# Two routed layers with group norms: one matmul for the second norm, two transposes of x1, the second layer's bias added on GpSimd

## The chip, the cores and the metric

One Trainium2 chip, all 8 cores, each with its own eighth of the tokens as its output. The metric is the device time in microseconds of the slowest core. Each core reads all of x, because the group norms need sums over whole images, and computes the output of one of the eight 128-token tiles of each image.

## The reference, cut to what matters

```python
# x: (32, 32, 32, 192) float32: 32 images of 1024 tokens, 192 channels; 32 groups of 6 channels
def _gn(v, G=32, eps=1e-05):      # mean and variance over all tokens of an image and 6 channels
    ...
    return ((g - m) / jnp.sqrt(s + eps)).reshape(v.shape)

def lif_multistep(x):             # over the leading axis, here the 32 images, in order
    def step(v, xt):
        v = v + (xt - (v - V_RESET)) / TAU      # TAU 2, V_RESET 0: v = (v + xt) / 2
        s = heaviside(v - V_TH)                 # V_TH 1
        v = V_RESET * s_d + v * (1.0 - s_d)     # v is dropped where it fired
        return (v, s)
    ...
# _L0: router over 4 experts, softmax, best 2 of 4, gelu(x W1e + b1e) weighted, times W2e, + b2e
x = x + _L0_conv_ref(_gn(x), ...)
# _L1: h = x W1 + b1 (768); s1 = lif(h); y = s1 W2 + b2 (192); s2 = lif(y)
x = x + _L1_conv_ref(_gn(x), ...)
```

## The kernel before, in words

The images go through a pipeline of iterations, i from -2, each cut into nine slots (0 to 8). Every engine runs its own program over the same iterations and slots, in the order in which the code issues; semaphores tie them. In iteration i an image is at four stages: image i + 2 has its first group norm (batch statistics on VectorE, averages over a group by a small matmul, the inverse root on GpSimd), image i goes through the first matmuls of the experts (`fc1`, TensorE; gelu on ScalarE; routing weights on VectorE; `mix` on GpSimd), image i - 1 through transposes, `fc2` and the residual sum x1 (L819, VectorE, four pairs of tiles, in slots 5 to 8), and image i - 2 has its second group norm and joins the spiking layer.

The second group norm needs sums of x1 and of its squares, per channel group, over all tokens. GpSimd adds the eight tiles of x1 to two (`sums_of_tiles`, L998 and L1001), ScalarE squares them, VectorE reduces both (L705, L710) into `sums2` of 2 halves x 2 kinds x 32 groups for each of 128 partitions. `group_norm2` (L396) multiplies with a matrix of ones, which sums over partitions: two matmuls of 64 columns, one for each half, accumulated in PSUM. `pick_groups2` (L716) multiplies with a mask that holds, for each channel's partition, a one-hot of its group, `means2` (L724) reduces; then follow the square, the variance (L728, L732, L737) and GpSimd's root (L971, L973). The half of `sums2` for the values of half 1 is zero.

`own_transposes` turns tile 0 of x1 (192 channels) so that channels lie on partitions: channels 0 to 127 in one block of PSUM (L405), and in the next block channels 64 to 191 (L406), over whose first 64 partitions a third transpose (L407) writes channels 128 to 191. So the tail of 64 channels stands twice, and the second copy is used for the rounding residue of float32r in `low` (L744), so that one matmul covers the tail's high and low parts.

The spiking layer goes by pairs of images (the last two alone). For a pair `lif1` runs in the even iteration (slots 1, 3, 4), the chains over 768 channels on VectorE (L828, L836, L837) from slot 4 of it to slot 0 of the next, `lif2` in the odd iteration (slots 0, 4), and the second layer's potentials u2 and spikes on VectorE in slots 1 and 6 of it. `second_carry` (L845, VectorE) makes v2/2 + b2/2, where b2/2 was made once by ScalarE (L507); `second_potentials` (L851) adds the matmul's sum, `second_spikes` makes v2 and the result, which SyncE stores. The table `plan` says in which slot each piece stands; at the end other slots hold (`LAST_PLACES`), with two groups of warm-up matmuls of 128 x 128 ones (L456) between.

The first group norm's averages lie in the same PSUM bank as `fc2`'s odd pairs (`gn1_out` in `f2_ps[1]`). `read_groups1` (L684) copies them to SBUF and signals gn1_read; `fc2` of an odd pair waits for gn1_read. The mean square (L689), the variance (L693) and its bound (L698) are made from the copy in slots 7 and 8.

GpSimd's program of an iteration i is: root of the second norm for image i - 2, `mix` for image i (eight of L987), sums of tiles for image i - 1, root of the first norm for image i + 2.

## Time and profile before

| | us |
|---|---|
| runs | 576.67, 628.64, 574.81 (median 576.67) |
| profiled execution, device time | 573.29 |
| its span on the slowest core (core 1) | 571.4 |
| spans of the other cores | 568.4 to 570.6 |
| granted TensorE clock, mean | 0.988 to 0.991 |

Busy share of the span on core 1: TensorE 97%, VectorE 90%, ScalarE 64%, GpSimd 56%. The span goes from the first to the last instruction; 1.9 us of the device time lie around it. A matmul's duration in the timeline is modelled and overlaps its neighbours, so what a matmul costs TensorE is read from the start of one to the start of the next. A float32 matmul shows as two passes, a transpose as one. A period of the order is two images, some 33.2 us.

### The profile page before, as it was taken

What the parts mean: (1) busy time and instruction counts of PE and PEld (TensorE: products, weight loads), DVE (VectorE), ACT (ScalarE), POOL (GpSimd) and SP (SyncE); (2) the same over time, 40 slices, a digit from 0 to 9 for tenths busy, and PEclk for the clock granted to TensorE, in tenths of its full rate; (3) what the DMA queues carried; (4) which work ended last, traced back from release to release, by engine and by line L of the source; (5) the groups of instructions that cost most, each with busy time, mean ns of one, the idle gap of its engine ahead of it and who ended that gap; (6) DMA issues with size and microseconds to landing.
All of it is one profiled execution on the core that took longest, in us unless ns stands there. A gap on an engine that the chain in (4) does not pass through costs nothing.

```text
span 571.4 us, 12333 instructions; the slowest of 8 cores (568.4 to 571.4 us)
## 1 busy us (share of the span) xinstructions
PE 554.4 (97%) x3850; PEld 543.6 (95%) x3850; DVE 516.2 (90%) x1699; ACT 368.2 (64%) x929; POOL 317.4 (56%) x496
## 2 busy tenths in 40 slices
PE   7998999999999999999999999999999999999995
PEld 6888999999999999999999999999999999999895
DVE  4777699999999999999999999999999999979776
ACT  2578775757767675766767576776757677674641
POOL 4357664566755455675545567654556765455620
PEclk8999899999999999999999999999999999999998
DMA  8933133434133343413234331323434232121000
GB/s 193 290 116 111 39 109 112 124 112 123 42 105 94 111 126 112 125 48 108 83 111 126 112 124 60 104 75 111 124 112 126 77 91 72 56 70 64 9 8 21
DMA packets 15852, 56.18 MB, mean 98 GB/s; under 512 B 2759, under 2 KB 8268, under 8 KB 12812
## 3 DMA queue, kind: packets, MB, share of 16 engines
q1 hardware_dynamic: 15788, 55.40, 32.8%
q8 instruction: 31, 0.51, 0.4%
q14 instruction: 33, 0.27, 0.2%
HBM read 52.25 MB, written 3.15 MB: 97 GB/s over the span
## 4 chain that ended last, share of the span: by engine, by line
PE 91%; issue 4%; DVE 1%; ACT 1%; POOL 1%; POOLq 1%; DVEq 0%
PE f_ps L385 16%; PE f_ps L386 15%; PE f_ps L345 14%; PE f_ps L347 14%; PE lif_ps L431 9%; PE lif_ps L449 8%; PE t_ps L371 5%; PE t_ps L372 5%; PE misc_ps L396 2%; PE f_ps L431 2%; PE misc_ps L405 1%; PE misc_ps L406 1%; PE misc_ps L407 1%; POOL mixed L987 1%; POOLq L947 1%
## 5 line engine op out<-in xcount | busy, mean ns | idle before, releaser
L987 POOL TENSOR_TENSOR mixed<-gelu,mixed 128x192 f32<-128x192 f32 x256 | 138.4, 573 | 19.8 <-DVE mixed L806 19.8
L345 PE MATMUL f_ps<-fc_w,xT 96*128 96x196 f32 x512 | 128.1, 331 | 3.7 <-ACT gelu L521 3.7
L385 PE MATMUL f_ps<-fc_main,hT_main 128*128 128x192 f32 x512 | 129.1, 333 | 0.7 <-DVE x L819 0.3
L971 POOL TENSOR_TENSOR rstd<-var,minus_half 128x2 f32<-128x2 f32 x32 | 22.4, 700 | 190.0 <-DVE var L737 190.0
L347 PE MATMUL f_ps<-fc_w,xT 97*128 97x196 f32 x512 | 127.6, 330 | 0.0
L386 PE MATMUL f_ps<-fc_tail,hT_tail 68*128 68x192 f32 x512 | 125.2, 325 | 0.0
L345 PEld LDWEIGHTS f_ps<-fc_w,xT 96*128 96x128 f32 x512 | 89.4, 190 | 4.6 <-ACT gelu L521 4.6
L347 PEld LDWEIGHTS f_ps<-fc_w,xT 97*128 97x128 f32 x512 | 91.5, 190 | 0.0
L386 PEld LDWEIGHTS f_ps<-fc_tail,hT_tail 68*128 68x128 f32 x512 | 90.4, 190 | 0.0
L385 PEld LDWEIGHTS f_ps<-fc_main,hT_main 128*128 128x128 f32 x512 | 83.7, 190 | 4.0 <-issue 3.4
L819 DVE TENSOR_TENSOR x<-f_ps,xs 128x384 f32<-128x384 f32 x128 | 70.3, 549 | 18.1 <-PE f_ps L386 18.1
L663 DVE BATCH_NORM_STATS2 bn<-xT 96x6 f32<-96x512 f32 x128 | 79.9, 675 | 6.8 <-DMA xT<-x_cols 6.8
L998 POOL TENSOR_TENSOR halves<-x 128x384 f32<-128x384 f32 x64 | 76.9, 1219 | 4.2 <-DVE x L819 4.1
L526 ACT ACTIVATE xT<-xT,shift,rstd 96x1024 f32<-96x1024 f32 x62 | 76.9, 1241 | 0.0
L554 ACT ACTIVATE squares<-x 128x768 f32<-128x768 f32 x64 | 54.1, 845 | 28.3 <-DVE x L819 28.0
L520 ACT ACTIVATE logits<-f_ps 128x8 f32<-128x8 f32 x128 | 22.3, 174 | 76.4 <-PE f_ps L347 73.9
L371 PE MATMUL t_ps<-ident,mixed 128*128 128x128 f32 x256 | 61.8, 274 | 0.3 <-POOL mixed L987 0.3
L521 ACT ACTIVATE gelu<-f_ps 128x384 f32<-128x384 f32 x128 | 61.9, 485 | 0.0
L372 PE MATMUL t_ps<-ident,mixed 128*68 128x128 f32 x256 | 61.5, 273 | 0.0
L705 DVE TENSOR_REDUCE sums<-squares 128x32 f32<-128x768 f32 x64 | 59.1, 944 | 0.5
L545 ACT ACTIVATE hT_main<-t_ps 128x256 f32<-128x256 f32 x128 | 48.7, 381 | 14.1 <-PE t_ps L372 13.9
L449 PE MATMUL lif_ps<-w_parts,spikes 128*128 128x192 f32 x384 | 51.9, 285 | 3.0 <-DVE spikes L837 3.0
(106 smaller groups left out, 1135.9 us busy)
## 6 DMA issues: line engine op xcount, KB each, us to landing
xs<-x_rows SPq DMA_DIRECT2D x32, 768.0 KB, 6.0
xT<-x_cols SPq DMA_DIRECT2D x31, 768.0 KB, 8.2
out<-result SPq DMA_DIRECT2D x32, 96.0 KB, 5.9
xT<-x_cols SPq DMA_DIRECT2D x2, 384.0 KB, 6.0
w_raw<-w_t SPq DMA_DIRECT2D x1, 576.0 KB, 16.6
u<-w_t SPq DMA_DIRECT2D x1, 384.0 KB, 14.6
u<-w_t SPq DMA_DIRECT2D x2, 192.0 KB, 15.8
fc_w<-fc_cat SPq DMA_DIRECT2D x2, 73.5 KB
```

Source lines behind the costliest of these rows:

```text
L345: nc.tensor.matmul(f1_out[p % 2][:, a, :], cols[0:CUT, 0, tile], fc1_w[0:CUT, 0, :], start=True, stop=False)
L347: last = nc.tensor.matmul(f1_out[p % 2][:, a, :], cols[:, 1, tile], fc1_w[:, 1, :], start=False, stop=True)
L371: nc.tensor.transpose(bank[:, P * a:P * a + P], tile[:, 0:P], ident[:])
L372: last = nc.tensor.transpose(bank[0:TAIL + E, 2 * P + P * a:2 * P + P * a + P], tile[:, P:CE], ident[:])
L385: nc.tensor.matmul(f2_out[p % 2][:, a, :], hT_main[:, tile], fc2_main[:], start=True, stop=False)
L386: last = nc.tensor.matmul(f2_out[p % 2][:, a, :], hT_tail[:, tile], fc2_tail[:], start=False, stop=True)
L449: last = nc.tensor.matmul(lif_ps[:, 0:C], spikes[:, m, n, :], w2_parts[:, m, part, :], start=m == 0 and part == 0, stop=m == M - 1 and par ...
L526: last = nc.scalar.activation(place, place, ACT.Identity, bias=shift1[:, g:g + 1], scale=rstd1[:, g:g + 1])
L663: last = nc.vector.bn_stats(bn1[:, g, h, :], cols[0:CUT, g, half])
L819: nc.vector.tensor_tensor(x1[:, tiles, :], f2_out[p % 2], xs[t % ROW_RING][:, tiles, :], ALU.add)\
L987: last = nc.gpsimd.tensor_tensor(mixed[i % 2][:, j, 0:C].rearrange("p (e u) -> p e u", e=E), gelu[i % 2][:, j, :].rearrange("p (e u) -> p ...
L998: nc.gpsimd.tensor_tensor(halves[:, 2 * h:2 * h + 2, :], x1[:, PAIRS * h:PAIRS * h + 2, :], x1[:, PAIRS * h + 2:PAIRS * h + 4, :], ALU.add)
```

## The change

Four edits. The second norm's matmul takes both halves of `sums2` at once (128 columns, one matmul instead of two), and the halves are added later, by a pick over 256 elements in place of 128 and a reduce over two axes. The third transpose leaves; the tail stands once in partitions 64 to 127, with channels 64 to 127 below it, the mask is laid out to fit, and `low` reads partitions 64 to 127 and writes the residue to partitions 0 to 63. The second layer's carry becomes v2 + b2 on GpSimd (`second_carry`), halved when VectorE makes u2; ScalarE's halving of b2 leaves; GpSimd makes each carry one image ahead, after the v2 of the image before. The first norm's mean square and variance are read straight from PSUM in slot 6 (only the means are copied), and gn1_read is signalled by the variance.

```diff
...
-        half_b2 = sb("half_b2", [P, C])
+        b2_rows = sb("b2_rows", [P, C])
...
@@ -392,10 +394,8 @@
                 pe.wait_ge(sums_ready, t + 1)

                 pe.wait_ge(x1T_ready, t + 1)
-                for h in range(2):
-                    last = nc.tensor.matmul(misc_ps[:, 0:2 * GROUPS], ones[:],
-                                            sums2[:, h, :, :].rearrange("p k g -> p (k g)"), start=h == 0, stop=h == 1)
-                last.then_inc(gn2_done, 1)
+                nc.tensor.matmul(misc_ps[:, 0:4 * GROUPS], ones[:], sums2[:].rearrange("p h k g -> p (h k g)"),
+                                 start=True, stop=True).then_inc(gn2_done, 1)

             def own_transposes(t):
                 pe.wait_ge(x1_ready, PAIRS * t + 1)
@@ -403,8 +403,7 @@
                 if t >= 1:
                     pe.wait_ge(gn2_read, t)
                 nc.tensor.transpose(misc_ps[:, 0:P], x1[:, 0, 0:P], ident[:])
-                nc.tensor.transpose(misc_ps[:, P:2 * P], x1[:, 0, C - P:C], ident[:])
-                nc.tensor.transpose(misc_ps[0:TAIL, P:2 * P], x1[:, 0, P:C], ident[:]).then_inc(x1T_written, 1)
+                nc.tensor.transpose(misc_ps[:, P:2 * P], x1[:, 0, C - P:C], ident[:]).then_inc(x1T_written, 1)

             def lif1(q, unit):
                 first, count = groups[q]
@@ -504,7 +503,6 @@
                     nc.scalar.activation(w1_hi[:], w1_raw, ACT.Identity)
                     nc.scalar.activation(w1_tail_hi[:], w1_tail_raw, ACT.Identity).then_inc(weights_hi, 1)
                 elif part == 1:
-                    nc.scalar.activation(half_b2[:], half_b2[:], ACT.Identity, scale=0.5)
                     nc.scalar.activation(w2_raw, w2_raw, ACT.Identity, scale=0.5).then_inc(halved, 1)
                 else:
                     act.wait_ge(halved, 1)
@@ -681,20 +679,21 @@
                 dve.wait_ge(gn1_done, i + 1)

                 dve.wait_ge(rstd1_ready, i)
-                nc.vector.tensor_copy(gstat1[:], gn1_out.rearrange("p (g k) -> p g k", g=2))\
-                    .then_inc(gn1_read, 1)
-
-            def mean_square1(i):
-                dve.wait_ge(gn1_read, i + 1)
-                land("square1", nc.vector.tensor_tensor(square1[:], gstat1[:, :, 0], gstat1[:, :, 0], ALU.mult))
+                means = gn1_out.rearrange("p (g k) -> p g k", g=2)[:, :, 0]
+                land("gmean1", nc.vector.tensor_copy(gmean1[:], means))
+
+            def mean_square1():
+                need("gmean1")
+                means = gn1_out.rearrange("p (g k) -> p g k", g=2)[:, :, 0]
+                land("square1", nc.vector.tensor_tensor(square1[:], means, gmean1[:], ALU.mult))

             def minus_variance1():
                 need("square1")
-                land("var1", nc.vector.scalar_tensor_tensor(var1[:], gstat1[:, :, 1], -GN_EPS, square1[:], ALU.add,
-                                                            ALU.add))
-
-            def bounded_variance1():
-                need("var1")
+                nc.vector.scalar_tensor_tensor(var1[:], gn1_out.rearrange("p (g k) -> p g k", g=2)[:, :, 1], -GN_EPS,
+                                               square1[:], ALU.add, ALU.add).then_inc(gn1_read, 1)
+
+            def bounded_variance1(i):
+                dve.wait_ge(gn1_read, i + 1)
                 nc.vector.tensor_scalar(var1[:], var1[:], -1.0, GN_EPS, ALU.mult, ALU.max).then_inc(var1_ready, 1)

             def sums_of_squares(t, h):
@@ -712,16 +711,18 @@

             def pick_groups2(t):
                 dve.wait_ge(gn2_done, t + 1)
-                sums = misc_ps[:, 0:2 * GROUPS].rearrange("p (k g) -> p k g", k=2).unsqueeze(1)
-                nc.vector.tensor_tensor(picked2[:], sums.to_broadcast([P, 2, 2, GROUPS]),
-                                        gmask[:].unsqueeze(2).to_broadcast([P, 2, 2, GROUPS]), ALU.mult)\
+                sums = misc_ps[:, 0:4 * GROUPS].rearrange("p (k g) -> p k g", k=4).unsqueeze(1)
+                nc.vector.tensor_tensor(picked2[:].rearrange("p m h k g -> p m (h k) g"),
+                                        sums.to_broadcast([P, 2, 4, GROUPS]),
+                                        gmask[:].unsqueeze(2).to_broadcast([P, 2, 4, GROUPS]), ALU.mult)\
                     .then_inc(gn2_read, 1)

             def means2(t):
                 dve.wait_ge(gn2_read, t + 1)

                 dve.wait_ge(rstd2_ready, t)
-                land("stat2", nc.vector.tensor_reduce(stat2[:], picked2[:], AX.X, ALU.add))
+                land("stat2", nc.vector.tensor_reduce(stat2[:], picked2[:].rearrange("p m h k g -> p m k h g"),
+                                                       AX.XY, ALU.add))

             def mean_square2():
                 need("stat2")
@@ -741,8 +742,8 @@
                 dve.wait_ge(hi_ready, q + 1)
                 values = x1T[q % T_RING]
                 nc.vector.tensor_tensor(x1n_lo[:, cols], values[:, 0, cols], x1n[:, 0, cols].bitcast(F32), ALU.subtract)
-                nc.vector.tensor_tensor(x1n[TAIL:P, 1, cols], values[TAIL:P, 1, cols],
-                                        x1n[TAIL:P, 1, cols].bitcast(F32), ALU.subtract).then_inc(lo_ready, 1)
+                nc.vector.tensor_tensor(x1n[0:P - TAIL, 1, cols], values[P - TAIL:P, 1, cols],
+                                        x1n[P - TAIL:P, 1, cols].bitcast(F32), ALU.subtract).then_inc(lo_ready, 1)

             def compare_logits(i):

@@ -836,24 +837,17 @@
                 land(f"chain {h}", nc.vector.scalar_tensor_tensor(v, u, 1.0, u, ALU.is_lt, ALU.mult))
                 nc.vector.tensor_scalar(spikes[:, blocks, n, :], u, 1.0, None, ALU.is_ge).then_inc(chain_done, 1)

-            def second_carry(q, n):
-
-                need("v2")
-                if groups[q][0] + n == 0:
-
-                    dve.wait_ge(halved, 1)
-                land("carry2", nc.vector.scalar_tensor_tensor(carry2[:], v2[:], 0.5, half_b2[:], ALU.mult, ALU.add))
-
             def second_potentials(q, n):
                 t = groups[q][0] + n
-                need("carry2")
+                dve.wait_ge(carry2_ready, t + 1)
                 dve.wait_ge(lif2_done, t + 1)
-                nc.vector.tensor_tensor(u2[:], lif_ps[:, 0:C], carry2[:], ALU.add).then_inc(y_read, 1)
+                nc.vector.scalar_tensor_tensor(u2[:], carry2[:], 0.5, lif_ps[:, 0:C], ALU.mult, ALU.add)\
+                    .then_inc(y_read, 1)

             def second_spikes(q, n):
                 t = groups[q][0] + n
                 dve.wait_ge(y_read, t + 1)
-                land("v2", nc.vector.scalar_tensor_tensor(v2[:], u2[:], 1.0, u2[:], ALU.is_lt, ALU.mult))
+                nc.vector.scalar_tensor_tensor(v2[:], u2[:], 1.0, u2[:], ALU.is_lt, ALU.mult).then_inc(v2_ready, 1)
                 dve.wait_ge(own_kept, t + 1)
                 dve.wait_ge(stored[t % RES_RING], 16 * (t // RES_RING))
                 nc.vector.scalar_tensor_tensor(result[t % RES_RING][:], u2[:], 1.0, own_x1[:, t % OWN_RING, :],
@@ -870,8 +864,6 @@

                     seconds = plan["second"].get((i, slot), [])
                     chains = plan["chain"].get((i, slot), [])
-                    for piece in seconds:
-                        second_carry(*piece)
                     for piece in chains:
                         chain_potentials(*piece)
                     if slot >= 5 and added:
@@ -925,13 +917,10 @@
                     if norm:
                         if slot == 6:
                             read_groups1(i + 2)
+                            mean_square1()
+                            minus_variance1()
                         elif slot == 7:
-                            mean_square1(i + 2)
-                    if norm:
-                        if slot == 7:
-                            minus_variance1()
-                        elif slot == 8:
-                            bounded_variance1()
+                            bounded_variance1(i + 2)
                     for q in plan["low"].get((i, slot), []):
                         low(q)
                     if slot == 8 and added:
@@ -962,7 +951,7 @@
                 pool.wait_ge(xhat_ready, i)
                 nc.gpsimd.tensor_tensor(rstd1[:], var1[:], minus_half[0:CUT, :].to_broadcast([CUT, 2]), ALU.pow)
                 fence()
-                nc.gpsimd.tensor_tensor(shift1[:], gstat1[:, :, 0], rstd1[:], ALU.mult).then_inc(rstd1_ready, 1)
+                nc.gpsimd.tensor_tensor(shift1[:], gmean1[:], rstd1[:], ALU.mult).then_inc(rstd1_ready, 1)

             def inverse_root2(t):
                 pool.wait_ge(var2_ready, t + 1)
@@ -1001,13 +990,32 @@
                 nc.gpsimd.tensor_tensor(halves[:, 0:2, :], halves[:, 0:2, :], halves[:, 2:4, :], ALU.add)\
                     .then_inc(halves_ready, 1)

+            def second_carry(t):
+
+                if t == 0:
+                    pool.wait_ge(second_in, 16 * SECOND_LOADS)
+                else:
+                    pool.wait_ge(v2_ready, t)
+                nc.gpsimd.tensor_tensor(carry2[:], v2[:], b2_rows[:], ALU.add).then_inc(carry2_ready, 1)
+
+            def second_carries(i, slots):
+
+                for slot in slots:
+                    for q, n in plan["second"].get((i, slot), []):
+                        if groups[q][0] + n + 1 < T:
+                            second_carry(groups[q][0] + n + 1)
+
             for i in range(-2, ITERATIONS):
+                if i == 4:
+                    second_carry(0)
+                second_carries(i, range(0, 4))
                 if 0 <= i - 2 < T:
                     inverse_root2(i - 2)
                 if 0 <= i < T:
                     mix(i)
                 if 0 <= i - 1 < T:
                     sums_of_tiles(i - 1)
+                second_carries(i, range(4, SLOTS))
                 if i + 2 < T:
                     inverse_root1(i + 2)
                 if i in (2, 3):
@@ -1034,7 +1042,7 @@
     average = (-(group[:CUT, None] == group[None, :CUT]).astype(np.float32) / per_group).astype(np.float32)
     mask = np.zeros((2 * P, GROUPS), np.float32)
     mask[:C] = -(group[:, None] == np.arange(GROUPS)[None, :]).astype(np.float32) / (per_group * H * W)
-    mask[C:] = mask[P:C]
+    mask[P:] = mask[C - P:C].copy()
     shared = {
         "fc1_cat": np.concatenate([fc1_w.reshape(E * HID, C), router_w]).T,
         "fc1_b": fc1_b.reshape(1, E * HID),
```

TensorE at the second norm in the middle of the program, before (misc_ps takes the sums, t_ps the transposed tiles, lif_ps the spiking layer):

```order
L371 MATMUL t_ps<-ident,mixed 128x128
L372 MATMUL t_ps<-ident,mixed 68x128
L396 MATMUL misc_ps<-sums,ones 128x64 [waits x1T_ready,sums_ready]
L396 MATMUL misc_ps<-sums,ones 128x64
L431 MATMUL lif_ps<-x1n,w_hi 128x256 [waits u1_ready]
L431 MATMUL lif_ps<-x1n,w_lo 128x256
```

and now:

```order
L373 MATMUL t_ps<-ident,mixed 128x128
L374 MATMUL t_ps<-ident,mixed 68x128
L397 MATMUL misc_ps<-sums,ones 128x128 [waits x1T_ready,sums_ready]
L430 MATMUL lif_ps<-x1n,w_hi 128x256 [waits u1_ready]
L430 MATMUL lif_ps<-x1n,w_lo 128x256
```

One matmul of 128 columns stands in place of two of 64, at the same place and with the same waits.

VectorE in slots 6 to 8 of an odd iteration, before (x is x1, u is u2, v is v2, gstat the first norm's averages):

```order
L845 SCALAR_TENSOR_TENSOR carry<-v,half_b 128x192 [waits dve_landed]
L819 TENSOR_TENSOR x<-f_ps,xs 128x384 [waits fc2_done]
L851 TENSOR_TENSOR u<-lif_ps,carry 128x192 [waits lif2_done,dve_landed]
L684 COPY gstat<-f_ps 96x4 [waits rstd1_ready,gn1_done]
L856 SCALAR_TENSOR_TENSOR v<-u 128x192 [waits y_read]
L859 SCALAR_TENSOR_TENSOR result<-u,own_x 128x192 [waits stored1,own_kept]
L819 TENSOR_TENSOR x<-f_ps,xs 128x384 [waits fc2_done]
L689 TENSOR_TENSOR square<-gstat 96x2 [waits gn1_read]
L693 SCALAR_TENSOR_TENSOR var<-gstat,square 96x2 [waits dve_landed]
L819 TENSOR_TENSOR x<-f_ps,xs 128x384 [waits fc2_done]
L698 TENSOR_SCALAR var<-var 96x2 [waits dve_landed]
```

and now:

```order
L820 TENSOR_TENSOR x<-f_ps,xs 128x384 [waits fc2_done]
L844 SCALAR_TENSOR_TENSOR u<-carry,lif_ps 128x192 [waits lif2_done,carry2_ready]
L683 COPY gmean<-f_ps 96x2 [waits rstd1_ready,gn1_done]
L688 TENSOR_TENSOR square<-f_ps,gmean 96x2 [waits dve_landed]
L692 SCALAR_TENSOR_TENSOR var<-f_ps,square 96x2 [waits dve_landed]
L850 SCALAR_TENSOR_TENSOR v<-u 128x192 [waits y_read]
L853 SCALAR_TENSOR_TENSOR result<-u,own_x 128x192 [waits stored1,own_kept]
L820 TENSOR_TENSOR x<-f_ps,xs 128x384 [waits fc2_done]
L697 TENSOR_SCALAR var<-var 96x2 [waits gn1_read]
L820 TENSOR_TENSOR x<-f_ps,xs 128x384 [waits fc2_done]
```

The carry is gone, u2 waits for GpSimd's semaphore, and the square and the variance have moved from slot 7 up behind the copy, ahead of v2.

GpSimd from the sums of tiles to the end of an odd iteration, before:

```order
L987 TENSOR_TENSOR mixed<-gelu,mixed 128x192 x7
L998 TENSOR_TENSOR halves<-x 128x384 [waits x1_ready,sums_ready]
L998 TENSOR_TENSOR halves<-x 128x384 [waits x1_ready]
L1001 TENSOR_TENSOR halves<-halves 128x384
L963 TENSOR_TENSOR rstd<-var,minus_half 96x2 [waits xhat_ready,var1_ready]
L965 TENSOR_TENSOR shift<-gstat,rstd 96x2
```

and now, with the next iteration's first instruction:

```order
L987 TENSOR_TENSOR halves<-x 128x384 [waits x1_ready,sums_ready]
L987 TENSOR_TENSOR halves<-x 128x384 [waits x1_ready]
L990 TENSOR_TENSOR halves<-halves 128x384
L999 TENSOR_TENSOR carry<-v,b_rows 128x192 [waits v2_ready]
L952 TENSOR_TENSOR rstd<-var,minus_half 96x2 [waits xhat_ready,var1_ready]
L954 TENSOR_TENSOR shift<-gmean,rstd 96x2
L960 TENSOR_TENSOR rstd<-var,minus_half 128x2 [waits normed,var2_ready]
```

The carry stands behind the sums of tiles and ahead of the root of the first norm. The other carry of a pair stands at the head of the odd iteration, ahead of the root of the second norm.

## Rows read from the trace of the kernel before

**Rows 1.** The page, part 4: shares of the span, by engine and line.

```profile
PE f_ps L385 16%; PE f_ps L386 15%; PE f_ps L345 14%; PE f_ps L347 14%; PE lif_ps L431 9%; PE lif_ps L449 8%; PE t_ps L371 5%; PE t_ps L372 5%; PE misc_ps L396 2%; PE f_ps L431 2%; PE misc_ps L405 1%; PE misc_ps L406 1%; PE misc_ps L407 1%; POOL mixed L987 1%; POOLq L947 1%
```

**Rows 2.** Windows, one pair of images: busy us (instructions) of each engine, granted clock.

```profile
285.49:318.66 33.17, 33.17 (x234) 32.62 (x234) 32.02 (x107) 22.48 (x57) 19.40 (x31) 1.00 0.35 102
```

**Rows 3.** Waits from 90 to 520 us: total us, times, longest us.

```profile
POOL rstd L971 <- DVE var L737: 159.3, 26, 6.7
POOL mixed L987 <- DVE mixed L806: 8.8, 14, 0.7
DVE x L819 <- PE f_ps L386: 7.4, 14, 0.6
DVE sums L710 <- POOL halves L1001: 2.7, 13, 0.2
PE f_ps L385 <- DVE x L819: 0.3, 1, 0.3
```

**Rows 4.** Timeline of TensorE: start us, us, what.

```profile
282.57 0.27 PE L407 MATMUL misc_ps<-ident,x 128*64 128x128 f32 x1
282.68 0.49 PE L385 MATMUL f_ps<-fc_main,hT_main 128*128 128x192 f32 x2
...
291.54 0.56 PE L396 MATMUL misc_ps<-sums,ones 128*128 128x64 f32 x4
291.91 1.56 PE L449 MATMUL lif_ps<-w_parts,spikes 128*128 128x192 f32 x12
```

**Rows 5.** Timeline of TensorE near the end.

```profile
555.00 2.86 PE L456 MATMUL t_ps<-ones 128*128 128x128 f32 x24
...
557.62 0.31 PE L431 MATMUL f_ps<-x1n,w_hi 128*128 128x128 f32 x1
```

**Rows 6.** Groups by form, VectorE: count, busy us, mean ns, idle before.

```profile
L819 DVE TENSOR_TENSOR x<-f_ps,xs 128x384 f32<-128x384 f32 x128 | 70.3, 549 | 18.1 <-PE f_ps L386 18.1
L845 DVE SCALAR_TENSOR_TENSOR carry<-v,half_b 128x192 f32<-128x192 f32 x32 | 11.4, 355 | 0.0
L851 DVE TENSOR_TENSOR u<-lif_ps,carry 128x192 f32<-128x192 f32 x32 | 11.2, 351 | 3.3 <-PE lif_ps L449 2.8
L689 DVE TENSOR_TENSOR square<-gstat 96x2 f32<-96x2 f32 x32 | 13.3, 417 | 0.1
L693 DVE SCALAR_TENSOR_TENSOR var<-gstat,square 96x2 f32<-96x2 f32 x32 | 13.2, 413 | 1.1
L716 DVE TENSOR_TENSOR picked<-misc_ps,gmask 128x128 f32<-128x128 f32 x32 | 9.0, 282 | 0.3 <-PE misc_ps L396 0.3
L724 DVE TENSOR_REDUCE stat<-picked 128x4 f32<-128x128 f32 x32 | 7.4, 230 | 0.1
```

**Rows 7.** Timeline of VectorE, small steps that follow one another.

```profile
553.74 0.16 DVE L728 TENSOR_TENSOR square<-stat 128x2 f32<-128x2 f32 x1
553.93 0.16 DVE L732 SCALAR_TENSOR_TENSOR var<-stat,square 128x2 f32<-128x2 f32 x1
```

**Rows 8.** Timeline of VectorE and GpSimd near the end.

```profile
546.00 1.00 POOL L998 TENSOR_TENSOR halves<-x 128x384 f32<-128x384 f32 x1 [3.28 <-DVE x L819]
546.13 1.02 DVE L744 TENSOR_TENSOR x1n<-x1T,x1n 64x128 fp32r<-64x128 f32 x1
...
557.12 0.29 DVE L744 TENSOR_TENSOR x1n<-x1T,x1n 64x128 fp32r<-64x128 f32 x1
```

**Rows 9.** Source line 987, GpSimd: ns min/median/max.

```profile
L987 POOL TENSOR_TENSOR mixed<-gelu,mixed x256: 498/503/817, 24.4 to 531.6; 128x192 f32<-128x192 f32 x128
```

**Rows 10.** Timelines of VectorE and TensorE in one odd iteration.

```profile
298.04 0.15 DVE L684 COPY gstat<-f_ps 96x4 f32<-96x4 f32 x1
...
298.88 0.49 PE L385 MATMUL f_ps<-fc_main,hT_main 128*128 128x192 f32 x2
```

**Rows 11.** Timeline of VectorE in the last iterations.

```profile
548.06 0.35 DVE L845 SCALAR_TENSOR_TENSOR carry<-v,half_b 128x192 f32<-128x192 f32 x1
...
568.26 0.36 DVE L851 TENSOR_TENSOR u<-lif_ps,carry 128x192 f32<-128x192 f32 x1 [1.80 <-PE lif_ps L449]
```

More of the change, by code:

```diff
@@ L148, in spiking_moe_kernel @@
         stat1 = sb("stat1", [CUT, 2, 2])
-        gstat1 = sb("gstat1", [CUT, 2, 2])
+        gmean1 = sb("gmean1", [CUT, 2])
         square1 = sb("square1", [CUT, 2])
@@ L173, in spiking_moe_kernel @@
         sums2 = sb("sums2", [P, 2, 2, GROUPS])
-        picked2 = sb("picked2", [P, 2, 2, GROUPS])
+        picked2 = sb("picked2", [P, 2, 2, 2, GROUPS])
         stat2 = sb("stat2", [P, 2, 2])
@@ L264, in spiking_moe_kernel @@
         y_read = sem("y_read")
+        v2_ready = sem("v2_ready")
+        carry2_ready = sem("carry2_ready")
         result_ready = sem("result_ready")
@@ L312, in _ @@
                 (half_b1[:], b1.rearrange("(m p) -> p m", p=P)),
-                (half_b2[:], b2.rearrange("(a c) -> a c", a=1).to_broadcast([P, C])),
+                (b2_rows[:], b2.rearrange("(a c) -> a c", a=1).to_broadcast([P, C])),
             ):
```

## The prediction

> **What bounds the kernel now.** I read the chain that ended last first. TensorE's lines hold nearly all of it, and the small jobs that this change touches stand in it: L396 with 2.2% of 571.4 us, and L405 to L407 behind it [rows 1]. The windows say the same of one pair of images, the unit in which the order repeats: in 33.17 us TensorE was busy for all 33.17, VectorE for 32.02, ScalarE for 22.48, GpSimd for 19.40, at a granted clock of 1.00, the 2.4 GHz level [rows 2]. So TensorE sets the pace and VectorE is only 1.15 us a pair behind it. The waits between 90 and 520 us show how close the two run. VectorE's residual add (L819) waited for TensorE's L386 14 times, 7.4 us, so about 0.5 us a pair. VectorE's L710 waited for GpSimd's sum of tiles 13 times, 2.7 us, so 0.2 us a pair. GpSimd's mix waited for VectorE's L806 14 times, 8.8 us. TensorE waited for VectorE once, 0.3 us [rows 3]. The reader is to see two things: each matmul column saved on TensorE shortens the span, and a second loop (VectorE's variance, GpSimd's mix and sum of tiles, VectorE's L710, statistics, variance again) is hardly shorter.
>
> **TensorE, the third transpose.** L407 starts at 282.57 and the next matmul at 282.68, so one transpose costs 0.11 us of TensorE's time, whatever its modelled 0.27 us says [rows 4]. 32 images x 0.11 = 3.5 us. Nothing hides it, since TensorE is the bound.
>
> **TensorE, the norm's matmul.** Before, two float32 matmuls of 64 columns are four passes: from 291.54 to the next group at 291.91, 0.37 us [rows 4], or 0.092 us a pass. After, one of 128 columns is two passes. The nearest row is the warm-up: the same ones as weights, 128 columns, 24 passes from 555.00 to 557.62 [rows 5], 0.109 us a pass. Bounds: if passes of this kind cost nothing more for being wider, 2 x 0.092 = 0.18 us; if each must wait out twice a 64-column pass, 0.37 us. I take 2 x 0.109 = 0.22, since that row has the shape of the new one, and so 0.15 us saved, 32 x 0.15 = 4.8 us (0 to 6.1). With the transpose this is 8.3 us (3.5 to 9.6), in all images but those of the start and the last one.
>
> **VectorE.** Durations are from the groups [rows 6]. The carry (L845, 355 ns x 32) leaves. In its place u2 reads PSUM with one more factor; L851 at 351 ns is the row for it and I charge nothing (a scalar_tensor_tensor, L845, costs the same as that tensor_tensor). Instructions of VectorE overlap by some 0.08 us, so the carry is worth 0.27 us of its time per image. The pick (L716, 282 ns for 128 elements) and the reduce behind it (L724, 230 ns) now go over 256. The slope from L851 to L819, both with one operand in PSUM, is (549 - 351)/192 = 1.03 ns an element, so +0.13 us each, +0.26 us per image; bounds 0 and a doubling, 0.51. The first norm's L689 and L693 take 417 and 413 ns for 96x2 elements, although the same operations in the second norm follow one another at 0.19 us (553.74, 553.93) [rows 7]. The difference is GpSimd. L744 shows it more crudely: 1.02 us for 64x128 elements while L998 ran on GpSimd from 546.00 to 547.00, and 0.29 us at 557.12 for the same shape with GpSimd idle [rows 8]. After the change the mean square and the variance each read one operand from PSUM and one from SBUF, like L819, whose mean of 549 ns in the same company shows no such stretch [rows 6]. I take 0.2 us each in place of 0.41, with bounds of 0.15 (gain 0.5 us per image) and 0.41 (no gain). In sum VectorE does -0.27 + 0.26 - 0.42 = about -0.4 us per image. That is 31.2 us in a pair against TensorE's new 33.17 - 2 x 0.26 = 32.65. As a stretch of work VectorE stays second. L744's new form writes other partitions; it reads two SBUF operands as before, and I charge it as before (down to 0.29 us, 17 times, if the place mattered, none of it on the path).
>
> The Trainium skill, SBUF — State Buffer, section "SBUF: two separate sides", says that VectorE's second pair of SBUF ports is shared with GpSimd as an exclusive lock, for a whole instruction, between an operation with two SBUF inputs and a GpSimd one that reads SBUF. By that rule, the trace agrees (1.02 against 0.29 us), and the added GpSimd instruction speaks against this change: it is one more holder of the lock, 32 times.
>
> **GpSimd.** The added carry is a tensor_tensor of 128x192 with both operands in SBUF, as L987, whose minimum is 498 and median 503 ns [rows 9]. 32 x 0.5 = 16 us of GpSimd's time, which had 33.17 - 19.40 = 13.8 us idle in a pair [rows 2], most of it before L971 (159.3 us in 26 waits, up to 6.7) [rows 3]. One carry of a pair waits there for the v2 of slot 1; behind it are the second norm's root and the mix, which wait for a variance that VectorE makes only in slot 4. The other comes behind the last sum of tiles and ahead of the first norm's root for image i + 2, which is then 0.5 us late for a normalisation half an iteration away. Neither u2 waits: its carry is made at least half an iteration ahead. What the lock can cost: the first carry starts as VectorE does the result (two SBUF inputs), the second as it does sums and statistics of one input. So 0 to 0.3 us per pair (the result op held for one carry at the worst 0.5); I take 0.
>
> **The new wait.** gn1_read now falls behind three dependent instructions. L684 starts at 298.04; two steps of 0.19 and a last 0.15 us put the signal at about 298.6 [rows 7, 10]. TensorE's fc2 of pair 3 of the image, which needs that bank, began at 298.88 [rows 10] and will come 0.11 us earlier, 298.77. Margin 0.1 to 0.2 us: no wait, but if VectorE is 0.3 us later there, 0.15 us in each of 16 pairs, 2.4 us, with ScalarE's hT copies queued behind.
>
> **The second loop.** On it lie +0.26 x 2 of picks and reduces and one of two carries (-0.27): +0.25 us a pair. Relief at the lock for GpSimd's mix and sums, where L689 and L693 lay: 0 to 0.2 us per image. Its slack now is between the 0.2 us of L710 (where VectorE waits for GpSimd, so none) and the 0.5 us of L819. With TensorE 0.52 us faster the loop would be 0.5 + 0.25 - 0.2 (relief) - slack (0.4) = 0.15 us a pair over TensorE. 14 pairs x 0.15 = 2.1 us given back.
>
> **Ends.** In the last iterations VectorE's carry at 548.06 stood on the path, 0.26 us; the wider pick and reduce of the last image, in the same stretch, put as much back. The last carry is hidden before and after: VectorE sits idle 1.80 us ahead of u2 at 568.26 [rows 11]. One GpSimd carry there may hold up VectorE's L828 by up to 0.3 us. I take 0 for both ends.
>
> **The sum.** 8.3 - 2.1 = 6.2 us. The profiled execution took 573.29 us, 571.4 of them the span: 567.1. The runs shown beside it, 574.81 and 576.67 (the median), are 1.5 and 3.4 us above; the mean of the three is 574.9, which gives 568.7 for a run like these. That is my forecast: 1.1% faster, which is within 2%, and 2% is about what a measurement of this kernel can tell from no change.
>
> **The rivals.**
> A. Nothing is given back: the second loop has 0.4 us of slack a pair, TensorE stays the only bound, and with the pass at its lower price the whole 8.3 to 9.6 us is kept. For: VectorE loses 0.4 us per image of busy time, and L819's waits. Against: L710's waits. 574.9 - 8.9 = 566.0.
> B. The second loop sets the pace already: no slack, relief just pays for the picks. For: L710 waits on GpSimd in nearly every pair; TensorE's pace of 33.17 us has some 0.2 us of stretched gaps. Against: L819 waits for TensorE. Change about 0, at most -2: 573.9.
> C. It ends slower: the same loop without slack, and no relief at the lock, because L689 and L693 were short enough to slip between GpSimd's instructions. Then the 0.25 us a pair of wider picks less a carry adds in full, or 0.45 with the reduce doubled to 460 ns. 14 pairs x 0.25 to 0.45 = 3.5 to 6.3 us slower: 578.4 to 581.2. It decides if no step of that loop waits for TensorE now, so that its slack is nil; with 0.25 us of slack a pair it is level with before. Against: the 14 waits of L819, 7.4 us, where TensorE paces VectorE.
> D. The matmul saves nothing: a 128-column pass behind a fresh load of the ones costs as two of 64 (0.37 us in all). Then 3.5 us of TensorE's time, 0 to 2 of it given back: 572.4.
>
> **How the numbers follow.** Forecast (565.5 to 571.5 by itself) 0.45; A 0.22; B 0.15; C 0.06; D 0.12. The range takes A's lower end with the spread between the runs (574.9 - 9.6 = 565.3, less 1.3 for a run like the profiled one, 564.0) and B with the upper of the runs, 576.5; what is left out is most of C and a tenth of A. Over 2% faster needs 11.5 us, more than every term together: only A with a gain that no row shows, 0.06. Over 2% slower needs double C's worst: 0.03. Within 2%: 0.91.
>
> **What would show it.** Right: the norm's matmul takes 0.22 us from its start to the next group's; a pair of images takes 32.8 us (32.65 in A, 33.2 in B, over 33.4 in C); L688 and L692 at about 0.2 us; GpSimd's L999 at 0.5 us; L819's wait for TensorE shrinks and L709's for GpSimd grows; no wait of TensorE on L692. Wrong: TensorE busy under 99% in a pair (then B or C, and the releaser says which), or the two passes 0.3 us or more apart (D).

## The result, and the profile after

The changed kernel took 577.57 us (median of 22 runs) against 575.0 us of the kernel before beside it: ratio 1.0042, 95% interval 1.0031 to 1.0053. It is 0.4% slower, within 2%, and outside the range that was given (564.0 to 576.5). In its profiled execution the span of the slowest core was 576.1 us. Here and below a time is the median of all executions of a kernel, while a ratio leaves out the slow ones, in which cores ran at a lower granted clock.

The page, part 4, shares of the span in the chain that ended last, by engine and by line. The first rows of the kernel before were TensorE's [rows 1]:

```profile
PE 40%; DVE 24%; POOL 18%; issue 10%; POOLq 4%; ACT 4%; DVEq 1%
POOL mixed L976 12%; PE f_ps L347 8%; PE f_ps L349 8%; PE f_ps L387 6%; PE lif_ps L430 6%; PE f_ps L388 6%; DVE bn L661 4%; POOLq L936 4%; DVE x L820 3%; POOL halves L990 2%; POOL halves L987 2%; PE f_ps L430 2%; DVE spikes L838 2%; DVE denom_e L776 2%; DVE v L837 1%
```

TensorE's share has gone from 91% (its largest parts are in [rows 1]) to 40%, and GpSimd's mix is the longest single line.

Windows of one pair of images on core 0 (us, then busy us and instructions of each engine, granted clock): the changed kernel in the first fence, the kernel before in the second, as on core 1 in [rows 2].

```profile
280.00:313.40 33.40, 32.87 (x228) 32.02 (x227) 31.48 (x105) 22.37 (x58) 20.77 (x32) 1.00 0.34 101
```

```profile
280.00:313.20 33.20, 33.20 (x234) 32.62 (x234) 32.08 (x107) 22.47 (x57) 19.43 (x31) 1.00 0.34 102
```

A pair takes 0.2 us longer though TensorE has six instructions less, and TensorE, busy for 32.87 of 33.40 us (98.4%), now has visible gaps. The waits of the changed kernel, core 0, 90 to 520 us (total us, times, longest us), against [rows 3]:

```profile
DVE sums L709 <- POOL halves L990: 16.8, 25, 1.2
PE f_ps L387 <- DVE x L820: 4.8, 13, 0.4
DVE x L820 <- PE f_ps L388: 1.9, 11, 0.2
```

VectorE's wait for GpSimd's sum of tiles has grown from 2.7 to 16.8 us, TensorE waits for VectorE, and VectorE's wait for TensorE has shrunk from 7.4 to 1.9 us.

Groups by form of the changed kernel, core 1 (count, busy us, mean ns, idle before), against [rows 6] and [rows 9]:

```profile
L745 DVE TENSOR_TENSOR x1n<-x1T,x1n 64x256 fp32r<-64x256 f32 x15 | 16.9, 1126 | 0.2
L999 POOL TENSOR_TENSOR carry<-v,b_rows 128x192 f32<-128x192 f32 x32 | 19.9, 623 | 38.3 <-DVE v L850 38.3
L715 DVE TENSOR_TENSOR picked<-misc_ps,gmask 128x256 f32<-128x256 f32 x32 | 13.3, 415 | 0.1
L724 DVE TENSOR_REDUCE stat<-picked 128x4 f32<-128x256 f32 x32 | 11.6, 363 | 0.1
L692 DVE SCALAR_TENSOR_TENSOR var<-f_ps,square 96x2 f32<-96x2 f32 x32 | 5.0, 155 | 1.1
L688 DVE TENSOR_TENSOR square<-f_ps,gmean 96x2 f32<-96x2 f32 x32 | 5.0, 155 | 1.1
```

Pick and reduce (L715, L724) took 133 ns more each. The variance and mean square (L692, L688) fell from 413 and 417 to 155 ns. The carry on GpSimd took 623 ns, not 500. The residue (L745) was as slow as before, 1126 ns (1131 then).

TensorE at the norm's matmul in two iterations, core 1, against [rows 4]: start us, us.

```profile
279.71 0.39 PE L397 MATMUL misc_ps<-sums,ones 128*128 128x128 f32 x2
279.93 0.39 PE L430 MATMUL lif_ps<-x1n,w_hi 128*128 128x256 f32 x1
...
295.29 0.39 PE L397 MATMUL misc_ps<-sums,ones 128*128 128x128 f32 x2
295.43 1.56 PE L448 MATMUL lif_ps<-w_parts,spikes 128*128 128x192 f32 x12
```

0.22 us to the next group in the first, 0.14 in the second, where it was 0.37.

**The loop.** GpSimd's timeline over one pair on core 0, kernel before (start us, us, what, and the wait before it):

```profile
276.94 0.70 POOL L971 TENSOR_TENSOR rstd<-var,minus_half 128x2 f32<-128x2 f32 x1 [5.52 <-DVE var L737]
278.62 4.68 POOL L987 TENSOR_TENSOR mixed<-gelu,mixed 128x192 f32<-128x192 f32 x8 [0.65 <-DVE mixed L806]
283.27 2.55 POOL L998 TENSOR_TENSOR halves<-x 128x384 f32<-128x384 f32 x2
285.97 1.14 POOL L1001 TENSOR_TENSOR halves<-halves 128x384 f32<-128x384 f32 x1
294.95 0.70 POOL L971 TENSOR_TENSOR rstd<-var,minus_half 128x2 f32<-128x2 f32 x1 [6.74 <-DVE var L737]
295.97 4.15 POOL L987 TENSOR_TENSOR mixed<-gelu,mixed 128x192 f32<-128x192 f32 x8
...
302.62 1.00 POOL L1001 TENSOR_TENSOR halves<-halves 128x384 f32<-128x384 f32 x1
...
310.13 0.70 POOL L971 TENSOR_TENSOR rstd<-var,minus_half 128x2 f32<-128x2 f32 x1 [5.52 <-DVE var L737]
```

and changed kernel:

```profile
278.85 0.70 POOL L960 TENSOR_TENSOR rstd<-var,minus_half 128x2 f32<-128x2 f32 x1 [5.23 <-DVE var L738]
280.54 5.27 POOL L976 TENSOR_TENSOR mixed<-gelu,mixed 128x192 f32<-128x192 f32 x8 [0.65 <-DVE mixed L807]
285.77 2.45 POOL L987 TENSOR_TENSOR halves<-x 128x384 f32<-128x384 f32 x2
288.36 0.99 POOL L990 TENSOR_TENSOR halves<-halves 128x384 f32<-128x384 f32 x1
297.07 0.70 POOL L960 TENSOR_TENSOR rstd<-var,minus_half 128x2 f32<-128x2 f32 x1 [3.89 <-DVE var L738]
298.10 3.99 POOL L976 TENSOR_TENSOR mixed<-gelu,mixed 128x192 f32<-128x192 f32 x8
...
304.53 1.00 POOL L990 TENSOR_TENSOR halves<-halves 128x384 f32<-128x384 f32 x1
305.50 0.59 POOL L999 TENSOR_TENSOR carry<-v,b_rows 128x192 f32<-128x192 f32 x1
...
312.31 0.70 POOL L960 TENSOR_TENSOR rstd<-var,minus_half 128x2 f32<-128x2 f32 x1 [5.23 <-DVE var L738]
```

The reader is to follow one lap: root of the second norm (even iteration), mix, the end of the sum of tiles, root (odd iteration), mix, sums, root again. Every step starts where the one before it ends, or after a stretch of VectorE's work in between. The stretches, as differences of such rows (an end is a start plus its duration), core 0. The four columns on the right are kernels of the experiments further down:

| us | before | changed | norm's matmul alone | carry alone | all but the norm's matmul | all but the first norm |
|---|---|---|---|---|---|---|
| root, even, to mix | 1.68 | 1.69 | 1.70 | 1.70 | 1.69 | 1.69 |
| mix to end of sums, even | 8.49 | 8.81 | 8.49 | 8.47 | 8.48 | 8.51 |
| end of sums to root, odd | 7.84 | 7.72 | 8.11 | 7.44 | 7.44 | 7.71 |
| root, odd, to mix | 1.02 | 1.03 | 1.22 | 1.03 | 1.02 | 1.02 |
| mix to end of sums, odd | 7.65 | 7.43 | 7.42 | 7.51 | 7.44 | 7.51 |
| end of sums to root, even | 6.51 | 6.78 | 6.78 | 6.65 | 6.52 | 6.80 |
| a pair | 33.19 | 33.46 | 33.72 | 32.80 | 32.59 | 33.24 |

The change is the sum of four entries: +0.27 in the last stretch (wide pick and reduce), -0.12 in the third (+0.26 for them, -0.38 for the carry that left), +0.32 in the second and -0.22 in the fifth. (On cores 1 and 3 of the kernel before the fourth and fifth read 1.22 and 7.42, with nearly the same sum.) That makes +0.25 us a pair, and 14 pairs of it are 3.5 us. On cores of the same number and nearly the same mean clock (core 2, 568.9 before and 572.0 after) the difference was 3.1 us, and of the medians 2.6. The steady part holds it: its 13 whole pairs took 431.7 us before and 434.9 after, as medians of the eight cores of the profiled executions.

Why the second stretch grew is seen on VectorE, core 0. The kernel before first:

```profile
279.58 0.56 DVE L819 TENSOR_TENSOR x<-f_ps,xs 128x384 f32<-128x384 f32 x1 [0.57 <-PE f_ps L386]
...
283.25 0.55 DVE L836 SCALAR_TENSOR_TENSOR v<-u 128x384 f32<-128x384 f32 x1
...
287.14 0.55 DVE L710 TENSOR_REDUCE sums<-halves 128x32 f32<-128x384 f32 x1
...
288.41 0.34 DVE L845 SCALAR_TENSOR_TENSOR carry<-v,half_b 128x192 f32<-128x192 f32 x1
288.79 0.36 DVE L851 TENSOR_TENSOR u<-lif_ps,carry 128x192 f32<-128x192 f32 x1
```

and the changed kernel, with one row of GpSimd:

```profile
281.10 0.56 DVE L820 TENSOR_TENSOR x<-f_ps,xs 128x384 f32<-128x384 f32 x1 [0.18 <-PE f_ps L388]
...
284.70 0.54 DVE L837 SCALAR_TENSOR_TENSOR v<-u 128x384 f32<-128x384 f32 x1
285.16 0.41 DVE L838 TENSOR_SCALAR spikes<-u 128x384 fp32r<-128x384 f32 x1
...
286.74 1.48 POOL L987 TENSOR_TENSOR halves<-x 128x384 f32<-128x384 f32 x1
286.82 0.54 DVE L829 SCALAR_TENSOR_TENSOR u<-v,u 128x384 f32<-128x384 f32 x1
...
289.39 0.55 DVE L709 TENSOR_REDUCE sums<-halves 128x32 f32<-128x384 f32 x1 [1.17 <-POOL halves L990]
```

A spike chain is three VectorE steps on 384 elements (L828, L836, L837 before; L829, L837, L838 now), and a pair of images has four chains. Before, the residual waited 0.57 us for TensorE, and the last two steps of the third chain (L836, L837) began at 283.25, as the mix ended (283.27). After, the wait is 0.18 us, the norm's small steps no longer lie ahead of those two, and L837 and L838 ran at 284.70 and 285.16, inside the mix (280.54 to 285.77). The mix took 5.23 us from its start to that of the sums, in place of 4.65.

The longer mix is not yet the loss. Those two steps cost GpSimd 0.59 us wherever they fall: before, the first add of the sums (L998) took 1.59 us with them beside it, and now it takes 1.01. What is new is the next step. The first step of the fourth chain (L829) began at 286.82, 0.08 us behind the second add (L987), which took 1.48 us in place of 1.00; the last add (L990) got 0.14 back. That is the +0.32 us, within the rounding of the rows. VectorE then stood 1.17 us before the sums of GpSimd's halves (L709). VectorE was early, and being early cost time.

### The profile page after: what moved, and what is told of

Its sections match the earlier page's. It is cut to its first block, busy times and chain, and to the rows that moved or that the text cites. A ratio compares the mean times of both kernels' runs of the same rounds, so it can differ in the third digit from the quotient of the medians.

```text
span 576.1 us, 12140 instructions; the slowest of 8 cores (572.0 to 576.1 us)
## 1 busy us (share of the span) xinstructions
PE 551.4 (96%) x3754; PEld 536.5 (93%) x3754; DVE 509.3 (88%) x1667; ACT 367.1 (64%) x928; POOL 337.7 (59%) x528
## 3 DMA queue, kind: packets, MB, share of 16 engines
q1 hardware_dynamic: 15788, 55.40, 34.2%
## 4 chain that ended last, share of the span: by engine, by line
PE 40%; DVE 24%; POOL 18%; issue 10%; POOLq 4%; ACT 4%; DVEq 1%
POOL mixed L976 12%; PE f_ps L347 8%; PE f_ps L349 8%; PE f_ps L387 6%; PE lif_ps L430 6%; PE f_ps L388 6%; DVE bn L661 4%; POOLq L936 4%; DVE x L820 3%; POOL halves L990 2%; POOL halves L987 2%; PE f_ps L430 2%; DVE spikes L838 2%; DVE denom_e L776 2%; DVE v L837 1%
## 5 line engine op out<-in xcount | busy, mean ns | idle before, releaser
L976 POOL TENSOR_TENSOR mixed<-gelu,mixed 128x192 f32<-128x192 f32 x256 | 144.4, 598 | 19.1 <-DVE mixed L807 19.1
L987 POOL TENSOR_TENSOR halves<-x 128x384 f32<-128x384 f32 x64 | 74.6, 1184 | 3.9 <-DVE x L820 3.7
```

The lines of the kernel that those rows point to most:

```text
L976: last = nc.gpsimd.tensor_tensor(mixed[i % 2][:, j, 0:C].rearrange("p (e u) -> p e u", e=E), gelu[i % 2][:, j, :].rearrange("p (e u) -> p ...
L987: nc.gpsimd.tensor_tensor(halves[:, 2 * h:2 * h + 2, :], x1[:, PAIRS * h:PAIRS * h + 2, :], x1[:, PAIRS * h + 2:PAIRS * h + 4, :], ALU.add)
```

## The experiments

All were compared with the kernel before. Four do one edit alone on the kernel before, two split the edit of the second norm, two undo one edit of the changed kernel. "Theory L" is that the loop sets the pace, "rival T" that TensorE does, "rival G" that GpSimd's added carry is what costs.

**The first norm's steps alone.**

```diff
-                nc.vector.tensor_copy(gstat1[:], gn1_out.rearrange("p (g k) -> p g k", g=2))
+                means = gn1_out.rearrange("p (g k) -> p g k", g=2)[:, :, 0]
+                land("gmean1", nc.vector.tensor_copy(gmean1[:], means))
...
-                land("square1", nc.vector.tensor_tensor(square1[:], gstat1[:, :, 0], gstat1[:, :, 0], ALU.mult))
+                land("square1", nc.vector.tensor_tensor(square1[:], means, gmean1[:], ALU.mult))
```

> The kernel before with one edit: the first norm's mean square and variance made from PSUM in slot 6. Theory L (a loop of VectorE's variance, GpSimd's mix and sums of tiles and VectorE's sums sets the pace; the small steps gone from slots 7 and 8 let VectorE's third spike chain start some 0.4 us earlier, in the middle of GpSimd's mix, where it takes the shared port): the even iteration's mix grows from 4.68 to 5.1 us or more, VectorE waits about 1 us for GpSimd's last sum of tiles, and the period of two images grows by 0.1 to 0.4 us, 1 to 6 us in all. Rival T (TensorE sets the pace, VectorE's lateness is local): period unchanged at 33.2, 0 +- 1 us. Rival G (the cost of the whole change is GpSimd's added carry): 0 or faster, as this kernel has no such carry.

Measured: 573.3 against 575.17 us, ratio 0.9966 (0.9947 to 0.9984), 1.9 us faster. Theory L was wrong here, in the direction as well. GpSimd's mix stayed at 4.65 to 4.68 us and the pair at 33.06 to 33.17. So this edit alone does not make VectorE early enough: the residual still waited 0.6 us for TensorE (14 times, 7.4 us), and the first step of the fourth chain began 0.54 us behind the second add. There it was VectorE's step that grew (0.88 us), and the add kept its 1.01.

**The norm's matmul alone.**

```diff
-                for h in range(2):
-                    last = nc.tensor.matmul(misc_ps[:, 0:2 * GROUPS], ones[:],
...
+                nc.tensor.matmul(misc_ps[:, 0:4 * GROUPS], ones[:], sums2[:].rearrange("p h k g -> p (h k g)"),
+                                 start=True, stop=True).then_inc(gn2_done, 1)
...
-                land("stat2", nc.vector.tensor_reduce(stat2[:], picked2[:], AX.X, ALU.add))
+                land("stat2", nc.vector.tensor_reduce(stat2[:], picked2[:].rearrange("p m h k g -> p m k h g"),
+                                                       AX.XY, ALU.add))
```

> The kernel before with one edit: one matmul of 128 columns for the second norm, and the halves added behind it (pick over 256, reduce over 256). Theory L: TensorE's 0.3 us a pair is worth nothing, since the picks lie on the loop, +0.25 us each half of it, so the period grows by 0.2 to 0.5 us: 3 to 7 us slower. Rival T: the period falls by 0.3 us, 4 to 5 us faster. Rival G: faster as well.

Measured: 582.51 us, ratio 1.0136 (1.0113 to 1.0158), 7.8 us slower, as theory L had it. GpSimd, core 0:

```profile
282.58 0.70 POOL L971 TENSOR_TENSOR rstd<-var,minus_half 128x2 f32<-128x2 f32 x1 [5.79 <-DVE var L737]
284.28 5.29 POOL L987 TENSOR_TENSOR mixed<-gelu,mixed 128x192 f32<-128x192 f32 x8 [0.66 <-DVE mixed L806]
289.53 1.97 POOL L998 TENSOR_TENSOR halves<-x 128x384 f32<-128x384 f32 x2
291.64 1.13 POOL L1001 TENSOR_TENSOR halves<-halves 128x384 f32<-128x384 f32 x1
300.88 0.70 POOL L971 TENSOR_TENSOR rstd<-var,minus_half 128x2 f32<-128x2 f32 x1 [7.00 <-DVE var L737]
```

From the sums' end (291.64 + 1.13 = 292.77) to the root at 300.88 there are 8.11 us, against 7.84 before (287.11 to 294.95). Nothing but the two operations grew there. The mix is as long as in the changed kernel (5.25 us to the start of the sums), yet mix and sums together take 8.49 us as before.

**Its two halves.** `mm_pe` takes the single matmul and leaves pick and reduce narrow, so that the sums of squares of half 1 are left out of the norm; `mm_dve` keeps two matmuls, each into its own columns, and widens them.

```diff
+                for h in range(2):
+                    last = nc.tensor.matmul(misc_ps[:, 2 * GROUPS * h:2 * GROUPS * h + 2 * GROUPS], ones[:],
+                                            sums2[:, h, :, :].rearrange("p k g -> p (k g)"), start=True, stop=True)
+                last.then_inc(gn2_done, 1)
```

> The kernel before with TensorE's half of the norm edit alone: one matmul of 128 columns, but pick and reduce stay at 128 elements, so the squares of half 1 are left out of the second norm. Theory L (the loop over VectorE and GpSimd sets the pace): TensorE's saving is worth nothing, period 33.1 to 33.2 us, 0 to 1 us faster in all. Rival T (TensorE sets it): period 32.9, 4 to 5 us faster.

> The kernel before with VectorE's half of the norm edit alone: two matmuls of 64 columns into columns of their own (TensorE's four passes stay), pick and reduce over 256. Theory L: each half of the loop grows by the 0.26 us by which pick and reduce grew, period 33.7, 7 to 8.5 us slower, as with the whole edit. Rival M (the wider matmul in the misc bank, not the picks, is what delays): 0 to 1 us slower.

Measured: `mm_pe` 575.04 against 575.49 us, 0.9989 (0.9973 to 1.0006): the interval holds 1, so TensorE's part is worth nothing that can be told from nothing. `mm_dve` 586.63 us, 1.0191 (1.0174 to 1.0209): slower by 11.1 us, more than the 7 to 8.5 expected. The last stretch and the third grew by the same 0.26 us as in the whole edit. In most pairs the second grew as well, from 8.49 to 8.96 us with a mix of 5.54 (a pair 34.2 us), and in the others not (33.74). The rival that blamed the wide matmul falls.

This kernel shows what goes with the second stretch, as both lengths occur in it, often on one core. Of 96 such stretches between 90 and 520 us on the eight cores, 30 took 8.5 us: in each of them the first step of the fourth chain (L830) began 0.84 us behind the second add, which took 1.01. The other 66 took 8.9 to 9.0 us: there L830 began 0.13 us ahead of that add, which took 1.32, and the mix was 5.54. In the changed kernel all 96 have L829 0.07 us behind the add and take 8.8 us, and in the kernel before all 96 have it 0.84 behind and take 8.5. What puts one pair at 0.84 and the next at -0.13 is open.

**Two transposes alone.**

```diff
-                nc.tensor.transpose(misc_ps[:, P:2 * P], x1[:, 0, C - P:C], ident[:])
-                nc.tensor.transpose(misc_ps[0:TAIL, P:2 * P], x1[:, 0, P:C], ident[:]).then_inc(x1T_written, 1)
+                nc.tensor.transpose(misc_ps[:, P:2 * P], x1[:, 0, C - P:C], ident[:]).then_inc(x1T_written, 1)
```

> The kernel before with one edit: two transposes instead of three. It touches TensorE alone, so it is the test of who sets the pace. Theory L: the period stays within 0.1 us of 33.2, 0 to 1.5 us faster in all. Rival T: the whole 0.22 us a pair comes off, 3 to 3.5 us faster.

Measured: 572.89 us, 0.9969 (0.9955 to 0.9983), 1.8 us faster, just over what theory L allowed and half of what theory T asked. A pair took 33.12 to 33.17 us, 0.02 to 0.07 less, where TensorE's instructions are 0.22 us less. The 13 steady pairs together gained 0.6 us (431.1 against 431.7, medians of the cores), and as much came off the stretch behind them (60.3 against 60.8). The rest is not located: the stretch ahead of them varies by over 2 us from core to core.

**The carry alone.**

```diff
-                land("carry2", nc.vector.scalar_tensor_tensor(carry2[:], v2[:], 0.5, half_b2[:], ALU.mult, ALU.add))
...
+                nc.gpsimd.tensor_tensor(carry2[:], v2[:], b2_rows[:], ALU.add).then_inc(carry2_ready, 1)
```

> The kernel before with one edit: the second layer's carry on GpSimd. Theory L: one carry of a pair (0.27 us) leaves the loop, so the loop becomes a little shorter than TensorE's own sequence; TensorE then bounds: 0 to 2 us faster. Rival T: no change, 0 +- 0.5 us. Rival G (the added GpSimd instruction holds up the queue or the shared port): 2 us or more slower, with VectorE's v2 and result at 0.65 us in place of 0.36 and GpSimd's root late.

Measured: 569.96 us, 0.9911 (0.9884 to 0.9937), 5.1 us faster, where I had thought of 2 at most. A pair, windows on core 0:

```profile
285.00:317.80 32.80, 32.80 (x234) 32.65 (x234) 31.31 (x106) 22.56 (x59) 20.49 (x32) 1.00 0.34 103
```

and the waits of that core from 90 to 520 us:

```profile
DVE x L820 <- PE f_ps L388: 10.7, 26, 0.6
DVE sums L711 <- POOL halves L993: 2.6, 13, 0.2
```

This kernel issues TensorE's instructions of the kernel before, all of them, and does a pair in 32.80 us. So the 33.20 busy us of 33.20 in the kernel before held 0.4 us a pair of waiting that its busy time does not show. Now the residual waits for TensorE in both iterations (26 times), and no wait of TensorE is left: here TensorE does bound. The gain in the third stretch is 0.40 us, more than the carry's 0.27, because u2 waited for the carry: 288.41 to 288.79 is 0.38 us in the rows of the kernel before above. Rival G falls: GpSimd's carry takes 620 ns, and v2 366 ns here. (In the changed kernel v2, L850, took 462 ns for 356 before; it took 457 in the next kernel as well, the one with the shortest pair, so that is not what costs.)

**All but the norm's matmul** (the changed kernel with that edit undone, the first diff of the second experiment reversed).

> The changed kernel with the norm's two matmuls and narrow pick and reduce put back, the other three edits kept. Theory L: the picks' 0.53 us a pair leave the loop, so 33.44 - 0.53 = 32.9 us, or less if GpSimd's even stretch from mix to sums shrinks back by its 0.33 us: 32.6 to 32.9; 7 to 12 us faster than the changed kernel, 5 to 9 us faster than the kernel before. Rival G (the combination fails because of the carry on GpSimd): no faster than before. If TensorE bounds instead, the period stops at 32.8 - 0.2 = 32.6.

Measured: 572.93 us as the median of six runs, against 575.49; the ratio, 0.9897 (0.9862 to 0.9932), rests on three of them (566.56, 570.83 and 571.67). One pair on core 0:

```profile
285.00:317.60 32.60, 32.60 (x232) 32.44 (x231) 31.23 (x105) 22.33 (x57) 20.43 (x32) 1.00 0.35 101
```

32.59 us is 0.21 less than with the carry alone, and TensorE's two transposes are 0.22: both bounded by TensorE. The steady saving of 0.6 us a pair would be 8.4 us in 14 pairs; the ratio says 5.9. The profiled execution shows why: two cores had a mean granted clock of 0.981 and spans of 568.8 and 569.9 us while the six others lay between 560.1 and 564.2, and the slowest core counts. On each of the two, eight even halves of a pair took 18.4 to 18.8 us instead of 17.6; from 165 to 182 us, for one, core 2 had a granted clock of 0.96 and core 0 of 1.00. This kernel beats both; so does the carry alone, and the two intervals do not part them.

**All but the first norm's steps** (the changed kernel with the copy of 96x4 and slots 7 and 8 back, the first diff reversed).

> The changed kernel with the first norm's mean square and variance put back into slots 7 and 8 (from a copy). Theory L with the lock: the even stretch of GpSimd from mix to sums is 8.81 us in the changed kernel against 8.48 in the kernel before; if the moved steps are what lets a third spike chain fall into the mix, it is 8.48 again, and the period 33.44 - 0.33 + 0.2 = 33.1 to 33.3: 2 to 5 us faster than the changed kernel. If the moved steps are innocent (as alone on the kernel before, where the stretch stayed at 8.49): 8.81 and 33.4 to 33.6 us, 0 to 2 us slower than the changed kernel.

Measured: 574.06 us, 0.9976 (0.9961 to 0.999), where the changed kernel had 1.0042, so about 3.8 us faster than that. GpSimd, core 0:

```profile
278.07 0.70 POOL L962 TENSOR_TENSOR rstd<-var,minus_half 128x2 f32<-128x2 f32 x1 [5.23 <-DVE var L737]
279.76 5.30 POOL L978 TENSOR_TENSOR mixed<-gelu,mixed 128x192 f32<-128x192 f32 x8 [0.65 <-DVE mixed L806]
285.03 1.97 POOL L989 TENSOR_TENSOR halves<-x 128x384 f32<-128x384 f32 x2
287.14 1.13 POOL L992 TENSOR_TENSOR halves<-halves 128x384 f32<-128x384 f32 x1
```

From 279.76 to 288.27 there are 8.51 us, the length of the kernel before, and the pair is 33.24 (the table). So the edit that is worth 0.34% on the kernel before costs 0.66% on top of the other three. The mix is still long here (5.27 us to the start of the sums), but the sums take 3.24 us, and not the 3.58 of the changed kernel. The rows of the second add, here, against 286.74 and 286.82 there:

```profile
286.00 1.00 POOL L989 TENSOR_TENSOR halves<-x 128x384 f32<-128x384 f32 x1
286.84 0.57 DVE L828 SCALAR_TENSOR_TENSOR u<-v,u 128x384 f32<-128x384 f32 x1
```

The bound of the first norm's variance (L696, 0.85 us) is back behind the third chain, and the chain's next step comes 0.84 us behind the second add. The two norm edits act together: the wide picks leave VectorE a wait for TensorE of 0.17 us instead of 0.57, the first norm's edit takes the small steps away, and of the kernels tried only the one with both has the step 0.07 us behind the add. (The wide picks with two matmuls came to a like place, 0.13 us ahead, in 66 of 96 cases, without the first norm's edit.) That the length of the stretch goes with this distance is shown; that the port shared with GpSimd is the means is argued from the rows.

Not tried: the carry with the transposes and without the first norm's edit, and the changed kernel with its carry back. Whether the first norm's edit adds anything to the kernel with the shortest pair is open.

## Why the prediction was wrong

**What bounds the kernel.** This step failed. "So TensorE sets the pace" rested on 33.17 busy us of 33.17 [rows 2] and on its share of the chain [rows 1]. The carry alone showed 32.80 us with the same instructions. The loop through VectorE and GpSimd was the longer of the two by 0.4 us. It had been seen ("hardly shorter"), and the sign was in [rows 3]: L710 waited for GpSimd once in every pair, and the wait for TensorE (L819, 279.58) fell while GpSimd was at its mix, beside the loop. That is why the time fell outside the range: with TensorE not the bound, hardly anything was left of the 8.3 us booked for it, and the loop's growth counted in full.

**TensorE's savings.** The prices were right (0.11 us for the transpose; 0.15 to 0.23 us for the matmul, 0.15 taken). Their worth was not: 4.8 us were booked for the matmul and `mm_pe` gave 0.5, which cannot be told from nothing; 3.5 for the transpose, and 1.8 came alone.

**Pick and reduce.** +0.13 us each, as forecast to the hundredth. They were booked as a part of VectorE's busy time that fits beside TensorE, and again in the loop at 0.25 us a pair after a carry. Alone they made the kernel 7.8 us slower.

**The carry.** Priced at 0.27 us; 0.38 with the wait of u2 for its landing. GpSimd took 0.62 us for it rather than 0.5, without harm.

**The second loop.** Its change was forecast at +0.25 - 0.2 less 0.4 of slack. Slack was none: the 0.4, taken from between L710's 0.2 and L819's 0.5 us, measures nothing, since L819's wait lies beside the loop, not on it. Relief by the first norm's edit was taken as 0.2 us a pair, and instead the even stretch grew by 0.32 us and the odd one shrank by 0.22.

**Rivals.** B and C described the place (the loop without slack) and C its price per pair, 0.25 us, which is what was measured. Its signs came too: a pair of 33.46 us, and TensorE busy under 99% of it. With 3.5 us for 14 pairs it gave 578.4 from a base of 574.9, and it was held at 0.06. That its number fits so well is in part luck. Its terms were +0.52 for the picks and -0.27 for the carry; the picks came to +0.53, the carry to -0.38, and the even stretch's +0.32 and the odd one's -0.22, which it did not have, make up the difference. Rivals A and D were wrong. The new wait for gn1_read did not show. (The range's lower end takes 1.3 us for a run like the profiled one, where 574.9 less 573.29 is 1.6; it changes nothing here.) The rule of the Trainium skill (SBUF — State Buffer, "SBUF: two separate sides") on the lock between VectorE and GpSimd bore on this, but not at the instruction that I applied it to: the added carry did no harm, and a step of the spike chain with two SBUF inputs, beside the second add of the sums (1.48 us in place of 1.00), did.

## What to carry to other kernels

A busy share of 100% on TensorE does not make it the bound, as its busy time can hold waits (33.20 us against 32.80 here for the same instructions): add up one lap of every other loop from start to start, and if a lap closes without a wait for the bound engine, that loop is the bound. Work moved off TensorE onto a loop with no slack costs its full length in every lap. Try edits one at a time and in pairs: here the four alone (first norm, second norm, transposes, carry) gave -0.34, +1.36, -0.31 and -0.89%, a sum of -0.18, and together +0.42%. Each moves the times at which VectorE's and GpSimd's steps meet, so their effects do not add.
